# Layer-0 attention heads: the mask of the diagonal blocks' maxima moved from TensorE to VectorE

## The chip, the cores and the metric

The kernel runs on one core of a Trainium2 chip. The metric is the device time of one execution in microseconds (us), as the median of several executions. Five engines work side by side and meet only through semaphores: TensorE (PE in the profile; its weight loads are PEld), VectorE (DVE), ScalarE (ACT), GpSimd (POOL) and SyncE (SP), which issues the transfers.

## The reference, cut to what matters

Two transformer layers run over a batch of 8 sequences of 512 tokens, 128 wide. Layer 0 has 16 heads of width 8 with relative positions. `_relative_shift` pads the position scores with one zero column and reshapes, so that the score of query i and key j comes from one of two places, by the side of the diagonal on which j lies:

```python
content = jnp.einsum('bihd,bjhd->bhij', q + u_bias, k)
pos = jnp.einsum('bihd,jhd->bhij', q + v_bias, p)
pos = _relative_shift(pos)
attn = jax.nn.softmax((content + pos) * scale, axis=-1)
head = jnp.einsum('bhij,bjhd->bihd', attn, v).reshape(B, S, Dm)
```

The softmax needs the largest score of each row ahead of the exponentials. Layer 1 is a causal attention with 16 half-width heads. Both layers end in a feed-forward part. The change touches layer 0's heads only.

## The kernel before, in words

The stage "layer-0 heads" takes 32 groups (`NG`), each of four heads (`GH`) of one sequence. A row of 512 keys is cut into four blocks of 128 (`NB`). Each group g passes through four steps, which run shifted against one another: while group g's exponentials are taken, the maxima of group g+1 are found, and groups g+2 and g+3 are prepared (rotation and projection of their position scores).

**The maxima.** A group has 20 units, u0 to u19, five for each head. Units 0 to 3 of a head (`ib < NB`) take a block of 128 queries against all 512 keys: one or two matmuls write a PSUM bank with scores that are right on one side of the diagonal block. The fifth unit (u4, u9, u14, u19) takes the other side's scores of the four diagonal blocks, 128 keys each: four matmuls (L983), and a fifth (L985), the identity times `mask_up4`, that adds a mask of 0 and a large negative number to all 512 columns. VectorE reduces each unit. For the first four it is one fused instruction, `tensor_tensor_reduce` (L1106), which adds `mask_main` and keeps the maximum in `row_max`; the profile shows it as `CUSTOM_DVE_ANT_0`, followed by a `DVE_READ_ACCUMULATOR2_ANT`. For the fifth it is one plain `tensor_reduce` (L1110) over four blocks of 128, into `row_max_diag`. When all 20 are done, `max_pad` (L1114) takes the larger of the two, TensorE turns it (`turn`, L993), and VectorE negates it (L1120) for the next group's exponentials.

**The banks.** The units share three PSUM banks (`front_bank`) with the projections (L958, `project`), the rotations (L947, `rotate`) and the turn. They are used in the order of the list `FRONT`:

```python
FRONT = ([("max", 1, u) for u in range(6)] + [("proj", 2, 1)] + [("max", 1, u) for u in range(6, N_MAX)]
         + [("rot", 3, 0), ("rot", 3, 1), ("turn", 1, 0)] + [("rot", 3, u) for u in range(2, N_ROT)]
         + [("proj", 3, 0)])
```

Entry number n uses bank n mod 3, so TensorE can write an entry only when the entry three places before it has been read (`front_free`). u5 waits in this way for u2, the projection behind u5 for u3, u6 for u4, u12 for u9, u13 for u10; the two rotations behind u19 wait for u17 and u18, and the turn for `max_pad`.

**The order on each engine** is written out by hand. TensorE's period has 16 slots s: in each of the first ten are two units of maxima and then an exponential's scores (`exp_unit`, L999 and L1001). Behind s = 2's units is the projection of group g+2; behind s = 3, 7, 11 and 15 the scores of a diagonal block (`exp_diag`) and, behind those, the product with the values (`values`, L1035), which waits for GpSimd's cut of the same probabilities (`cut`, ending in L1203). At s = 10 come two rotations, at s = 11 the turn and two more, and so on; s = 15 has the second projection, whose eviction by ScalarE (L1245) the next period's u0 waits for. VectorE's period is: the 20 maxima, `max_pad`, a rotation (L1094, two instructions), the negation, three rotations. GpSimd's is: a cut, the splitting of the projected scores (L1181, L1183, after ScalarE's evictions L1245 and L1247), two cuts, two additions (L1171), a cut, two additions. The first six and the last eight groups are written out; those between run in a loop of six.

Of the kernel before, what the change touches and what calls it, by code (L numbers as in the profile page):

```python
# [30 lines left out]
ALU = mybir.AluOpType  # L31
ACT = mybir.ActivationFunctionType
AX_X = mybir.AxisListType.X

P = 128
# [3 lines left out]
NB = S // P  # L39
# [15 lines left out]
MAX_ROW = KM + KC  # L55
K_BUFS = 3
LOW, UP = (2, 1), (0, 2)
# [15 lines left out]
def build(nc, a, out):  # L73
    with ExitStack() as ctx:
        def sb(name, shape, dt=F32, scope=ctx):
            return scope.enter_context(nc.sbuf_tensor(name, shape, dt))
# [27 lines left out]
        identb = sb("identb", [P, P], BF16)  # L104
# [3 lines left out]
        mask_up4 = sb("mask_up4", [P, S], BF16)  # L108
# [215 lines left out]
        def hsb(name, shape, dt=F32):  # L324
            return sb(name, shape, dt, heads_scope)
# [5 lines left out]
        qx = [hsb(f"qx{i}", [MAX_ROW + 1, 2, GH, S], BF16) for i in range(K_BUFS)]  # L331
        kt3 = [hsb(f"kt3_{i}", [MAX_ROW + 1, 3, GH, S], BF16) for i in range(K_BUFS)]
# [9 lines left out]
        row_max, row_max_diag = hsb("row_max", [P, GH, NB]), hsb("row_max_diag", [P, GH, NB])  # L342
        max_pad = hsb("max_pad", [P, NB, P], BF16)
        neg_max = hsb("neg_max", [P, S], BF16)
        junk = [hsb(f"junk{i}", [P, S], BF16) for i in range(3)]
# [35 lines left out]
        class Count:  # L381
# [7 lines left out]
            def at(self, value):  # L389

                return value + self.credit
# [389 lines left out]
        h0_max_ready, h0_max_used, h0_padded = Count("h0_max_ready"), Count("h0_max_used"), Count("h0_padded")  # L781
# [20 lines left out]
        def front_place(kind, off, u):  # L802

            return FRONT_AT[(kind, off, u)] % RING
# [135 lines left out]
        def h0_t(pe):  # L940
# [26 lines left out]
            def max_unit(g, k, times, u):  # L967
                n, h, ib = g + 1, u // (NB + 1), u % (NB + 1)
                dst = front_free(pe, g, "max", 1, u)
                if u == 0:  # L970
                    pe.wait_ge(h0_qk_loaded[k].sem, h0_qk_loaded[k].at(32 * (times + 1)))
                    pe.wait_ge(h0_built[k].sem, h0_built[k].at(BUILD * (times + 1)))
                if ib < NB:
                    i0, w = ib * P, (ib + 1) * P
                    mm = nc.tensor.matmul(dst[:, 0:w], qx[k][0:MAX_ROW, 0, h, i0:w], kt3[k][0:MAX_ROW, LOW[ib // 2], h, 0:w],
                                          start=True, stop=True, skip_group_check=True)
                    if w < S:
                        mm = nc.tensor.matmul(dst[:, w:S], qx[k][0:MAX_ROW, 1, h, i0:w], kt3[k][0:MAX_ROW, UP[ib // 2], h, w:S],  # L978
                                              start=False, stop=True, skip_group_check=True)
                else:  # L980
                    for t in range(NB):
                        cols = slice(t * P, (t + 1) * P)
                        nc.tensor.matmul(dst[:, cols], qx[k][0:MAX_ROW, 1, h, cols], kt3[k][0:MAX_ROW, UP[t // 2], h, cols],  # L983
                                         start=(t == 0), stop=False, skip_group_check=True)
                    mm = nc.tensor.matmul(dst[:, :], identb[:, :], mask_up4[:, :], start=False, stop=True, skip_group_check=True)  # L985
                mm.then_inc(h0_max_ready.sem, 1)

            def turn(g):
# [75 lines left out]
            for n in range(3):  # L1064
                for h in range(GH):
                    rotate(n - 3, 3, n % 2, n // 2, h)
                project(n - 3, 3, 0)
                if n == 0:
                    project(-2, 2, 1)
                if n == 1:  # L1070
                    project(-1, 2, 1)
                    pe.wait_ge(h0_init, H0_INIT)
                    for u in range(N_MAX):
                        max_unit(-1, 0, 0, u)
                    turn(-1)
# [10 lines left out]
        def h0_v(v):  # L1086
            ve = nc.vector

            def rotation(n, h):
                for x, (dst, table) in enumerate(((rot_c, rot_cos), (rot_s, rot_sin))):  # L1090
                    if x == 0:
                        v.wait_ge(h0_added.sem, h0_added.at(GH * n + h - 1))
                    v.wait_ge(h0_rot_ready.sem, h0_rot_ready.at(N_ROT * n + 2 * h + x + 1))
                    ve.tensor_tensor(dst[h % 2][:, :], front_bank[front_place("rot", 3, 2 * h + x)][:, :], table[:, :],  # L1094
                                     ALU.mult).then_inc(h0_rot_used.sem, 1)

            def maxima(n):
                for u in range(N_MAX):
                    h, ib = u // (NB + 1), u % (NB + 1)
                    ring = front_place("max", 1, u)  # L1100
                    src = front_bank[ring]
                    due = at(v, h0_max_ready, N_MAX * n + u + 1)
                    v.wait_ge(h0_init, H0_INIT)
                    v.wait_ge(h0_max_ready.sem, due)
                    if ib < NB:
                        ve.tensor_tensor_reduce(out=junk[ring][:, :], in0=src[:, :], in1=mask_main[:, ib, :], scale=1.0, scalar=-3.0e38,  # L1106
                                                op0=ALU.add, op1=ALU.max, accum_out=row_max[:, h, ib:ib + 1]
                                                ).then_inc(h0_max_used.sem, 1)
                    else:
                        ve.tensor_reduce(row_max_diag[:, h, :], src[:, :].rearrange("p (t j) -> p t j", t=NB), AX_X,  # L1110
                                         ALU.max).then_inc(h0_max_used.sem, 1)
                v.wait_ge(h0_max_used.sem, h0_max_used.at(N_MAX * (n + 1)))
                v.wait_ge(h0_turned.sem, h0_turned.at(n))
                ve.tensor_tensor(max_pad[:, :, 0:P:32].rearrange("p t h -> p h t"), row_max[:, :, :], row_max_diag[:, :, :],  # L1114
                                 ALU.max).then_inc(h0_padded.sem, 1)

            def negate(n):
                v.wait_ge(h0_turned.sem, h0_turned.at(n + 1))
                v.wait_ge(h0_neg_sent.sem, h0_neg_sent.at(SENT * n))
                ve.tensor_scalar(neg_max[:, :], front_bank[front_place("turn", 1, 0)][:, :], -1.0, None,  # L1120
                                 ALU.mult).then_inc(h0_negated.sem, 1)

            def period(g, ahead=4):
                if ahead >= 1:
                    maxima(g + 1)
                if ahead >= 3:
                    rotation(g + 3, 0)
                if ahead >= 1:
                    negate(g + 1)
                if ahead >= 3:  # L1130
                    for h in range(1, GH):
                        rotation(g + 3, h)

            def clear_rows(i):
                for rows in (slice(32, 64), slice(64, 96)):
                    ve.memset(qvs[i][rows], 0.0).then_inc(h0_rows, 1)
                    ve.memset(wps[i][rows], 0.0).then_inc(h0_rows, 1)

            clear_rows(0)
            clear_rows(1)  # L1140
            ve.memset(max_pad[:, :, :], 0.0).then_inc(h0_init, 1)
            ve.memset(a_f32[:, :, :, :], 0.0).then_inc(h0_init, 1)
            for x in range(2):
                ve.tensor_copy(kt3[0][0:KM, x], tab_hi[0:KM, x * HALF:x * HALF + S].unsqueeze(1).broadcast_to([KM, GH, S])
                               ).then_inc(h0_init, 1)
            ve.tensor_copy(kt3[0][0:KM, 2, :, 0:HALF], tab_hi[0:KM, S:S + HALF].unsqueeze(1).broadcast_to([KM, GH, HALF])
                           ).then_inc(h0_init, 1)
            ve.tensor_copy(kt3[0][0:KM, 2, :, HALF:S], tab_hi[0:KM, 0:HALF].unsqueeze(1).broadcast_to([KM, GH, HALF])
                           ).then_inc(h0_init, 1)
            v.wait_ge(h0_init, H0_INIT)  # L1150
            for n in range(3):
                for h in range(GH):
                    rotation(n, h)
                if n == 1:
                    maxima(0)
                    negate(0)
            for g in range(GROUP_LOOP):
                period(g)
            with v.Fori(1, GROUP_ROUNDS) as r:
                for j in range(GROUP_LOOP):  # L1160
                    period(GROUP_LOOP * r + j)
            for g in range(GROUP_LOOP * GROUP_ROUNDS, NG):
                period(g, ahead=min(4, NG - 1 - g))
# [1402 lines left out]
```

## Time and profile before

| | us |
|---|---|
| median of 3 runs | 2500.25 (2499.66 to 2503.45) |
| the profiled execution, its own time | 2501.16 |
| its span, first to last instruction | 2499.4 |
| TensorE busy (share of the span) | 1980.2 (79%) |
| VectorE busy | 1402.6 (56%) |
| ScalarE busy | 1161.6 (46%) |
| GpSimd busy | 823.4 (33%) |
| first and last `max_pad` of the heads stage, start | 369.7 and 1188.4 |

Busy times are sums over stages with different limits, and TensorE's matmuls overlap, so its busy share is no measure of how near it is to its peak. A change in one stage is read from that stage's own rows: what each engine was doing, and which wait ended last.

### The profile page before, as it was taken

What the parts mean: (1) busy time and instruction counts of PE and PEld (TensorE: products, weight loads), DVE (VectorE), ACT (ScalarE), POOL (GpSimd) and SP (SyncE); (2) the same over time, 40 slices, a digit from 0 to 9 for tenths busy, and PEclk for the clock granted to TensorE, in tenths of its full rate; (3) what the DMA queues carried; (4) which work ended last, traced back from release to release, by engine and by line L of the source; (5) the groups of instructions that cost most, each with busy time, mean ns of one, the idle gap of its engine ahead of it and who ended that gap; (6) DMA issues with size and microseconds to landing.
All of it is one profiled execution on the core that took longest, in us unless ns stands there. A gap on an engine that the chain in (4) does not pass through costs nothing.

```text
span 2499.4 us, 42298 instructions
## 1 busy us (share of the span) xinstructions
PE 1980.2 (79%) x12378; PEld 1001.9 (40%) x12378; DVE 1402.6 (56%) x3387; ACT 1161.6 (46%) x2094; POOL 823.4 (33%) x941
## 2 busy tenths in 40 slices
PE   2645159999999999999489999999983898983666
PEld 1222015555555555555234444444431444441222
DVE  2644256766766676766234343443424888885673
ACT  1423044544444444545245545556441666663444
POOL 1222236766666666776211222212223000000000
PEclk9767559999999999999789999999995999997888
DMA  4344345555555455554111312233213333332110
GB/s 173 114 147 144 135 102 103 102 117 109 110 108 109 96 121 110 104 117 84 48 57 62 104 45 90 72 102 103 80 47 84 86 82 83 88 78 72 59 59 26
DMA packets 159930, 233.44 MB, mean 93 GB/s; under 512 B 21708, under 2 KB 97366, under 8 KB 158358
## 3 DMA queue, kind: packets, MB, share of 16 engines
q1 hardware_dynamic: 159766, 231.45, 36.4%
q8 instruction: 79, 1.29, 0.2%
q14 instruction: 85, 0.70, 0.1%
HBM read 121.31 MB, written 76.20 MB: 79 GB/s over the span
## 4 chain that ended last, share of the span: by engine, by line
PE 53%; DVE 12%; issue 11%; SPq 7%; POOL 6%; ACT 6%; DMA 4%; DVEq 1%; POOLq 0%; ACTq 0%
PE max L1747 10%; SPq L375 5%; PE exp L958 3%; PE outsum L1968 3%; PE maxdiag L1035 3%; PE max L999 2%; PE max L1001 2%; DMA qs_d<-part_q 2%; PE max L1938 2%; POOL prob L1203 2%; PE exp L1726 1%; PE exp L947 1%; PE expdiag L1726 1%; PE expdiag L1727 1%; PE exp L1728 1%
## 5 line engine op out<-in xcount | busy, mean ns | idle before, releaser
L1106 DVE CUSTOM_DVE_ANT_0 junk<-exp,mask_main 128x512 bf16<-128x512 f32 x320 | 212.7, 687 | 186.3 <-PE exp L978 151.5
L1265 ACT ACTIVATE prob<-max 128x512 f32<-128x512 f32 x320 | 187.4, 597 | 278.1 <-PE max L1001 275.4
L1747 PE MATMUL max<-hid,down_w 128*128 128x512 f32 x640 | 294.4, 604 | 4.1 <-ACT hid L1677 3.3
L1001 PE MATMUL max<-qx,kt 113*128 113x128 bf16 (+1 forms) x1184 | 216.6, 242 | 0.0
L999 PE MATMUL max<-kx,tx 128*128 128x128 bf16 (+1 forms) x1184 | 215.5, 243 | 0.0
L1171 POOL TENSOR_TENSOR a_full<-rot_c,rot_s 128x512 f32<-128x512 f32 x128 | 161.4, 1272 | 157.4 <-DVE rot_s L1094 157.2
L1644 POOL TENSOR_TENSOR moe<-moe,term 128x512 f32<-128x512 f32 x64 | 81.4, 1272 | 352.3 <-DVE term L1543 344.9
L1747 PEld LDWEIGHTS max<-hid,down_w 128*128 128x128 f32 x640 | 121.7, 193 | 151.4 <-issue 129.8
L1265 ACT ACTIVATE prob<-expdiag 128x512 f32<-128x512 f32 x192 | 115.7, 603 | 138.6 <-PE expdiag L1001 138.6
L425 ACT ACTIVATE ln_squared<-ln_centered 128x512 f32<-128x512 f32 x48 | 30.2, 630 | 292.6 <-DVE ln_centered L442 292.6
L1203 POOL TENSOR_TENSOR prob<-prob,prob_diag 128x512 f32<-128x512 f32 x128 | 162.5, 1269 | 10.7
L2013 DVE CUSTOM_DVE_ANT_0 junk_h<-max,mask_main 128x256 bf16<-128x256 f32 (+3 forms) x352 | 160.3, 482 | 6.5 <-PE max L1938 4.8
L1677 ACT ACTIVATE hid<-exp,up_b 128x512 f32<-128x512 f32 x160 | 103.6, 687 | 127.0 <-PE exp L1728 126.7
L1106 DVE CUSTOM_DVE_ANT_0 junk<-expdiag,mask_main 128x512 bf16<-128x512 f32 x192 | 131.5, 685 | 45.2 <-PE expdiag L978 43.4
L2079 ACT ACTIVATE prob_h<-expdiag 128x512 f32<-128x512 f32 (+3 forms) x256 | 112.2, 439 | 83.6 <-PE expdiag L1958 82.7
L1035 PE MATMUL maxdiag<-prob,val 128*32 128x512 f32 x1024 | 136.4, 604 | 12.2 <-POOL prob L1203 12.1
L2079 ACT ACTIVATE prob_h<-exp 128x512 f32<-128x512 f32 (+3 forms) x256 | 101.3, 435 | 80.4 <-PE exp L1958 76.3
L947 PE MATMUL exp<-qvs,wps 96*128 96x512 bf16 x192 | 75.7, 405 | 72.2 <-DMA wps<-ws_d 55.5
L1001 PEld LDWEIGHTS max<-qx,kt 113*128 113x128 bf16 x1184 | 116.4, 98 | 27.6 <-issue 0.8
L1938 PE MATMUL max<-k_h,q_h 96*128 96x256 bf16 (+3 forms) x352 | 86.8, 306 | 46.2 <-DMA val_h<-vx_d 31.1
L999 PE MATMUL expdiag<-kx,tx 128*128 128x128 bf16 (+1 forms) x608 | 119.7, 247 | 0.2 <-DMA nm_d<-neg_max 0.2
L999 PEld LDWEIGHTS max<-kx,tx 128*128 128x128 bf16 x1184 | 116.1, 98 | 9.0 <-ACT prob L1265 1.0
(309 smaller groups left out, 4657.5 us busy)
## 6 DMA issues: line engine op xcount, KB each, us to landing
kt<-ks_d SPq DMA_DIRECT2D x32, 576.0 KB, 8.3
vx_d<-vx SPq DMA_DIRECT2D x16, 1024.0 KB, 4.9
qx<-a_hi SPq DMA_DIRECT2D x128, 128.0 KB, 4.2
o_d<-out_sb SPq DMA_DIRECT2D x64, 256.0 KB, 2.1
w_all<-w_d SPq DMA_DIRECT2D x8, 2048.0 KB, 10.0
qs_d<-part_q SPq DMA_DIRECT2D x96, 128.0 KB
ks_d<-part_k SPq DMA_DIRECT2D x96, 128.0 KB
qx<-qs_d SPq DMA_DIRECT2D x32, 384.0 KB, 5.0
```

The costliest lines, as they stand in the source:

```text
L375: sp.dma_start(groups(dst, b)[:, slot * DH:(slot + 1) * DH].rearrange("g d (h n) -> g (d h) n", h=GH), parts[order[slot]][:, :]).then_inc( ...
L999: nc.tensor.matmul(dst[:, cols], tx[:, c0:c0 + P], kx[k][:, h, f, a0:a1], start=start, stop=False, skip_group_check=True)
L1001: return nc.tensor.matmul(dst[:, cols], kt3[k][0:MAX_ROW + 1, (UP if up else LOW)[f], h, j0:j0 + P], qx[k][0:MAX_ROW + 1, up, h, i_lo:i_hi ...
L1035: mm = nc.tensor.matmul(out_bank0[32 * h:32 * h + 32, :], val[par][:, jb, h, :], prob[(k + jb) % 3][:, h, :], start=(jb == 0), stop=(jb == ...
L1106: ve.tensor_tensor_reduce(out=junk[ring][:, :], in0=src[:, :], in1=mask_main[:, ib, :], scale=1.0, scalar=-3.0e38, op0=ALU.add, op1=ALU.ma ...
L1171: eng.tensor_tensor(a_full[:, h], rot_c[h % 2][:, :], rot_s[h % 2][:, :], ALU.add).then_inc(h0_added.sem, 1)
L1203: eng.tensor_tensor(blk, blk, dia, ALU.add).then_inc(h0_cut.sem, 1)
L1265: nc.scalar.activation(prob[(k + jb) % 3][:, h, :], exp_ring[((GH + 1) * jb + h) % 3][:, :], ACT.Exp, scale=SCALE).then_inc(h0_exp_used.se ...
L1747: mm = nc.tensor.matmul(out_ap, down_w[:, EXPERTS[i], c, :], hid[i % 2][:, c, :], start=(c == 0 and i != 1), stop=(c == HC - 1 and i != 0))
L1938: nc.tensor.matmul(dst[:, 0:w], q_h1[k][0:KP, h, i0:w], k_h1[k][0:KP, h, 0:w], start=True, stop=True).then_inc(h1_max_ready.sem, 1)
L2013: ve.tensor_tensor_reduce(out=junk_h1[m % MAX_BANKS][:, 0:w], in0=src[:, 0:w], in1=mask_main[:, NB - 1, S - w:S], scale=1.0, scalar=-3.0e3 ...
L2079: nc.scalar.activation(prob_h1[jb][:, h, :], exp_ring1[u % EXP_BANKS][:, jb * P:S], ACT.Exp, scale=SCALE).then_inc(h1_exp_used.sem, 1)
```

## The change

The fifth unit's mask is no longer added by TensorE: the matmul L985 goes, and the last of the four block matmuls signals instead. VectorE no longer uses one plain maximum over four blocks but four fused instructions, each on one block of 128 columns, which add the block's part of `mask_up4` and keep the maximum in one column of `row_max_diag`. The last of the four signals.

```diff
                     for t in range(NB):
                         cols = slice(t * P, (t + 1) * P)
-                        nc.tensor.matmul(dst[:, cols], qx[k][0:MAX_ROW, 1, h, cols], kt3[k][0:MAX_ROW, UP[t // 2], h, cols],
-                                         start=(t == 0), stop=False, skip_group_check=True)
-                    mm = nc.tensor.matmul(dst[:, :], identb[:, :], mask_up4[:, :], start=False, stop=True, skip_group_check=True)
+                        mm = nc.tensor.matmul(dst[:, cols], qx[k][0:MAX_ROW, 1, h, cols], kt3[k][0:MAX_ROW, UP[t // 2], h, cols],
+                                              start=(t == 0), stop=True, skip_group_check=True)
                 mm.then_inc(h0_max_ready.sem, 1)
...
                     else:
-                        ve.tensor_reduce(row_max_diag[:, h, :], src[:, :].rearrange("p (t j) -> p t j", t=NB), AX_X,
-                                         ALU.max).then_inc(h0_max_used.sem, 1)
+                        for t in range(NB):
+                            blk = slice(t * P, (t + 1) * P)
+                            last = ve.tensor_tensor_reduce(out=junk[ring][:, blk], in0=src[:, blk], in1=mask_up4[:, blk], scale=1.0,
+                                                           scalar=-3.0e38, op0=ALU.add, op1=ALU.max,
+                                                           accum_out=row_max_diag[:, h, t:t + 1])
+                        last.then_inc(h0_max_used.sem, 1)
```

## Rows read from the trace of the kernel before

**Rows 1.** Busy time by stretch: PE, PEld, DVE, ACT, POOL, TensorE's clock, transfers.

```profile
1000.00:1100.00 100.00, 95.25 (x862) 55.53 (x856) 69.79 (x176) 50.02 (x93) 73.45 (x92) 1.00 0.54 111
```

**Rows 2.** VectorE in order of time, one written-out group: start, duration, line, operation.

```profile
1072.24 0.69 DVE L1106 CUSTOM_DVE_ANT_0 junk<-exp,mask_main 128x512 bf16<-128x512 f32 x1 [3.38 <-PE exp L978]
...
1074.09 0.69 DVE L1106 CUSTOM_DVE_ANT_0 junk<-exp,mask_main 128x512 bf16<-128x512 f32 x1
...
1079.97 0.69 DVE L1110 TENSOR_REDUCE row_max_diag<-exp 128x4 f32<-128x512 f32 x1
...
1085.65 0.69 DVE L1106 CUSTOM_DVE_ANT_0 junk<-expdiag,mask_main 128x512 bf16<-128x512 f32 x1 [1.35 <-PE expdiag L978]
...
1087.49 0.69 DVE L1110 TENSOR_REDUCE row_max_diag<-expdiag 128x4 f32<-128x512 f32 x1
1088.21 0.23 DVE L1114 TENSOR_TENSOR max_pad<-row_max,row_max_diag 128x16 bf16<-128x16 f32 x1
...
1098.24 0.69 DVE L1106 CUSTOM_DVE_ANT_0 junk<-exp,mask_main 128x512 bf16<-128x512 f32 x1 [3.38 <-PE exp L978]
```

**Rows 3.** TensorE in order of time, the same group.

```profile
1073.90 0.38 PE L985 MATMUL exp<-mask_up,identb 128*128 128x512 bf16 x1
1074.22 0.23 PE L975 MATMUL expdiag<-kt,qx 112*128 112x128 bf16 x1
...
1074.83 1.09 PE L958 MATMUL exp<-a_full,proj_w 128*64 128x256 f32 x8 [0.22 <-DVE row_max L1106]
...
1081.32 0.39 PE L975 MATMUL expdiag<-kt,qx 112*128 112x512 bf16 x1
...
1083.65 0.22 PE L1001 MATMUL expdiag<-qx,kt 113*128 113x128 bf16 x1
1084.12 1.06 PE L1035 MATMUL maxdiag<-prob,val 128*32 128x512 f32 x8 [0.25 <-POOL prob L1203]
...
1088.20 0.27 PE L1001 MATMUL expdiag<-qx,kt 113*128 113x256 bf16 x1
1088.59 0.38 PE L993 MATMUL expdiag<-identb,max_pad 128*128 128x128 bf16 x4
...
1089.64 0.39 PE L947 MATMUL exp<-qvs,wps 96*128 96x512 bf16 x1 [0.21 <-DVE rot_s L1094]
```

**Rows 4.** GpSimd in order of time, the same group: the end of its first cut.

```profile
1082.79 1.27 POOL L1203 TENSOR_TENSOR prob<-prob,prob_diag 128x512 f32<-128x512 f32 x1
```

**Rows 5.** Groups by line and shape: count, busy us, mean ns, idle before and releaser.

```profile
L1106 DVE CUSTOM_DVE_ANT_0 junk<-exp,mask_main 128x512 bf16<-128x512 f32 x320 | 212.7, 687 | 186.3 <-PE exp L978 151.5 <-PE exp L975 34.7
...
L1110 DVE TENSOR_REDUCE row_max_diag<-exp 128x4 f32<-128x512 f32 x96 | 65.9, 686 | 2.1 <-PE exp L985 2.1
...
L985 PE MATMUL exp<-mask_up,identb 128*128 128x512 bf16 x96 | 37.8, 394 | 0.0
...
L2013 DVE CUSTOM_DVE_ANT_0 junk_h<-max,mask_main 128x128 bf16<-128x128 f32 x96 | 27.6, 288 | 4.8 <-PE max L1938 3.8
```

**Rows 6.** VectorE in order of time in layer 1's heads: the same fused instruction, several widths.

```profile
1934.19 0.28 DVE L2013 CUSTOM_DVE_ANT_0 junk_h<-max,mask_main 128x128 bf16<-128x128 f32 x1
1934.40 0.08 DVE L2013 DVE_READ_ACCUMULATOR2_ANT row_max<- 128x1 f32 x1
1934.40 0.42 DVE L2013 CUSTOM_DVE_ANT_0 junk_h<-max,mask_main 128x256 bf16<-128x256 f32 x1
...
1935.30 0.69 DVE L2013 CUSTOM_DVE_ANT_0 junk_h<-max,mask_main 128x512 bf16<-128x512 f32 x1
...
1936.03 0.21 DVE L2020 CAST max_pad<-row_max 128x16 bf16<-128x16 f32 x1
```

**Rows 7.** VectorE in order of time, one group of the loop.

```profile
740.91 0.69 DVE L1110 TENSOR_REDUCE row_max_diag<-expdiag 128x4 f32<-128x512 f32 x1
741.63 0.23 DVE L1114 TENSOR_TENSOR max_pad<-row_max,row_max_diag 128x16 bf16<-128x16 f32 x1
```

**Rows 8.** The chain of waits, the same loop group: start, us, what.

```profile
740.23 0.22 PE expdiag L985
```

## The prediction

> **What bounds the kernel now.** First the busy time by stretch, in the middle of the heads stage [rows 1]: in 100 us TensorE is busy for 95.25 at a granted clock of 1.00 (the 2.4 GHz level), VectorE for 69.79, GpSimd for 73.45. That looks like a stage bound by TensorE, from which a matmul is taken. The second view corrects it: the engines in order of time, one group from u0 to the next u0. VectorE starts u0 at 1072.24 and the next group's at 1098.24, so a period is 26.00 us [rows 2]. In it TensorE waits several times, and I asked of each wait what it ends on [rows 3]:
>
> - The projection behind u5 starts at 1074.83, released by VectorE's `row_max`: u3, begun at 1074.09 [rows 2], ends at 1074.78.
> - The product with the values starts at 1084.12, released by GpSimd's cut, which ends at 1082.79 + 1.27 = 1084.06 [rows 4]. TensorE's matmul ahead of it started at 1083.65 and holds the engine for 0.06 (128 columns), so TensorE waited 1084.12 - 1083.71 = 0.41 us.
> - The turn starts at 1088.59. TensorE was free at 1088.20 + 0.11 and waited 0.28 for `max_pad`. The rotation behind waits for VectorE again (0.21 idle at 1089.64).
>
> Between the last two VectorE runs without a gap: u16 at 1085.65, u17, u18, then u19's plain maximum at 1087.49, `max_pad` at 1088.21 [rows 2]. So the loop that sets the period is: ScalarE's eviction, u0 to u3 on VectorE, the projection, ScalarE's eviction, GpSimd's splitting and cut, the product with the values, u16 to u19 on VectorE, `max_pad`, the turn, the rotations, the second projection, the next eviction. Of the four diagonal units only u19 lies on it, and with VectorE's instruction, not TensorE's mask.
>
> **The change part by part.**
>
> *Removed: 128 mask matmuls* (4 units in 32 groups). One is listed at 394 ns [rows 5], but that counts its pipeline; in the chain of waits it takes 0.22 us before the next matmul goes [rows 8]. So TensorE is freed of 4 x 0.22 = 0.88 us in a group, 128 x 0.22 = 28 us in all. Where do they go?
>
> - u4: the mask starts at 1073.90 and lets go at 1074.12; u5 starts at 1074.22, held by u2's bank, and the projection at 1074.83, held by u3 [rows 3]. VectorE's u0 to u3 don't move, so neither does the projection: nothing is gained.
> - u9 and u14: the time from here to the product with the values ends in the 0.41 us of waiting for GpSimd, whose splitting and cut hang on the projection just named. A gain only lengthens that wait.
> - u19: TensorE comes to the turn 0.22 earlier and waits for `max_pad` as much longer.
>
> So I cost the removed matmuls at nothing. The cover is VectorE at u2, u3 and u19, and GpSimd at the values; without any cover it would be 28 us.
>
> *Added: four fused maxima for one plain one.* The shape exists in layer 1's heads, 128x128 at 288 ns [rows 5], and there one sees the pitch: begun at 1934.19, the next fused instruction begins at 1934.40, so 0.21, where 512 columns take 0.61 (1935.30, and 0.08 of the accumulator's reading that overlaps) [rows 6]. The plain maximum is followed by the next instruction after about 0.61 too (0.61 is also the fused one's pitch here: u16 to u19 start within 1.84, three pitches [rows 2]). Four blocks at 0.21 are 0.84, so a diagonal unit costs VectorE 0.23 more. At the end it is measured to `max_pad`: today it starts 0.72 after u19's maximum, in a written-out group and in the loop alike [rows 2, 7]. After the change three pitches of 0.21 and the last instruction's way: the fused 512-column one in layer 1 lets a dependent one go 0.73 after its start [rows 6], of which 0.61 - 0.21 = 0.40 are the extra columns, so 0.33 for 128. That makes 0.63 + 0.33 = 0.96, and with the hundredth that rounding hides **0.25 more**.
>
> Where does it lie?
>
> - u4: VectorE is later for u4 and u5 alone, and then waits for TensorE through the projection. Hidden.
> - u9: u12 waits for its bank, and u13 for u10 behind it; u13's wait is there already today (1081.32 [rows 3]), so TensorE moves by 0.25 from here to the product with the values: 1083.71 becomes 1083.96, still ahead of 1084.06. Hidden, with 0.10 to 0.16 left. If the 0.25 were 0.45, the rest would show.
> - u14: read behind u13, nobody waits for it until u17, beyond the product with the values. Hidden.
> - u19: nothing covers it. `max_pad`, the turn, the two rotations that wait for VectorE, and by TensorE's order all that follows, the second projection and the next u0, come 0.25 later.
>
> The wait on `h0_max_ready` is still one per unit, and no transfer or queue is moved: SyncE sends the negated maxima as before, 0.25 later within a period that is as much longer. ScalarE and GpSimd have the same instructions.
>
> At this place a rule speaks against the change more strongly. The Trainium skill, "VectorE: DVE Perf Modes", section "The TRN2 errata", counts a VectorE instruction from PSUM as 120 cycles and one per column, at 0.96 GHz, and advises tiles of 512 or more, since many small ones pay the fixed part each time. As an estimate from that page: 4 x 258 ns against 658 ns, 0.37 more for a unit, and a sum of 2513 by it. The trace bears out the direction, and with 0.08 a smaller fixed part in the pitch (0.21 and 0.61) [rows 6].
>
> *The sum.* There are 31 groups with a turn in their period: 31 x 0.25 = 7.75 us. Ahead of the first, a single round of 20 maxima stands alone without exponentials, with VectorE one instruction behind the other: between 0 and 4 x 0.25, of which I take all, 1.0. The profiled execution took 2501.16, and 8.75 more is 2509.9. The median of the runs is 0.9 below that execution: **2509 us**.
>
> The bounds of the unknowns. The trace has no four 128-column instructions in a row. From below, at the pitch of 0.21, they cost 0.23; from above, with no overlap at all and the accumulator read in between, 4 x (0.288 + 0.083) = 1.48 [rows 5, 6] against 0.69, 0.8 more. I take the pitch, since it is seen on the very instruction. For the mask, the gain is between 0 and 28 us; I take 0, since at each of its four places a wait on another engine ends later.
>
> **The rivals.**
>
> - *The blocks don't overlap.* Were they to follow one another at their full 288 ns, a unit would take 1.15 instead of 0.69: 0.47 more at u19, and 0.06 more at the values, where the cover is 0.41. 31 x 0.53 + 1.9 is 18 us: 2519; at the upper bound of 0.8 it is 31 x (0.8 + 0.39) + 3, or 2540. For it: small instructions in a row aren't in the trace. Against it: a 128-column one let the next go after 0.21 with the accumulator read beside it [rows 6]. Chance 0.14.
> - *The two cancel.* VectorE's 0.25 at u19 is recovered where TensorE bounds the rest of the period: TensorE comes early to the rotations and VectorE finishes them while it works on exponentials. Then the time is 2498 to 2504. Against it: the rotation behind the turn waits for VectorE today [rows 3]. Chance 0.18.
> - *TensorE was the bound, and the kernel gets faster.* The chain of waits does run over the mask at u19 in a loop group [rows 8], and the 95 busy in 100 [rows 1] agree. If the turn were waiting on TensorE and not on `max_pad`, the 0.22 there would be gained in 31 groups: 7 us, 2493; with all four masks it is 28, 2472. It decides if u16 to u19 have gaps on VectorE. Against it: `max_pad` starts 0.72 after u19's maximum in that loop group as well [rows 7], and in the written-out group it ends 0.15 ahead of the turn, which TensorE could have begun 0.28 earlier [rows 2, 3]. The chain picks one of two near-equal paths. Chance 0.13.
>
> **How the numbers follow.** My forecast has 0.55, with a range of its own from 2504 to 2514 (0.1 more or less on the values' cover or on a block row is 3 us in 31 groups; the loop's return adds a few). What this kernel's measurement can tell from no change is about 0.2%, 5 us. Faster by more takes the third rival, 0.13; within it, nearly all of the second and a little of mine, 0.19; slower, the rest, 0.68. The range that holds 8 in 10 takes in the second rival and the lower part of the first: 2497 to 2516.
>
> **What would show it.** After the change VectorE should show rows of 128x128 at 0.21 pitch on L1110's successor, 512 of them; `max_pad` 0.96 to 0.97 after the first block of u19; the period 26.25 where it was 26.00; the product with the values still released by GpSimd, with some 0.16 of waiting left; the projection behind u5 still released by VectorE's `row_max` at the same distance from u0. I am wrong if the pitch is nearer to 0.3, if the values' wait is used up, or if the turn follows `max_pad` no more closely than now.

## The result, and the profile after

| | before, us | after, us |
|---|---|---|
| median of 4 runs each | 2499.95 (2498.52 to 2503.45) | 2550.15 (2546.57 to 2551.35) |
| the profiled execution, its own time | 2501.16 | 2546.57 |

The kernel is slower: the ratio of the times is 1.0192, with a 95% interval from 1.0175 to 1.0209. That is 50 us by the medians and 45.4 by the two profiled executions (the one after is the shortest of its four). The forecast was 2509, with a range up to 2516; it has the right sign and misses by 41 us.

The first question is in which stage the time lies. A line's own view gives an instruction's count, its shortest, median and longest duration in ns, and its first and last start. `max_pad` is written once per group in both heads stages, so two of its lines cut the execution into five parts. In the kernel before:

```profile
L1114 DVE TENSOR_TENSOR max_pad<-row_max,row_max_diag x32: 227/228/231, 369.7 to 1188.4; 128x16 bf16<-128x16 f32 x32
...
L2020 DVE CAST max_pad<-row_max x32: 206/208/246, 1922.9 to 2256.4; 128x16 bf16<-128x16 f32 x32
```

The same two lines of the kernel after:

```profile
L1117 DVE TENSOR_TENSOR max_pad<-row_max,row_max_diag x32: 227/228/232, 369.2 to 1200.6; 128x16 bf16<-128x16 f32 x32
...
L2023 DVE CAST max_pad<-row_max x32: 206/208/240, 1934.0 to 2301.3; 128x16 bf16<-128x16 f32 x32
```

With the starts to a hundredth, as the order of time has them:

| part | before | after | more |
|---|---|---|---|
| up to the first `max_pad` of layer 0's heads | 369.74 | 369.24 | -0.50 |
| layer 0's heads, 31 periods | 818.65 | 831.40 | +12.75 |
| between the two heads stages | 734.48 | 733.32 | -1.16 |
| layer 1's heads, 31 periods | 333.56 | 367.35 | **+33.79** |
| the rest | 244.73 | 245.26 | +0.53 |
| sum | 2501.16 | 2546.57 | +45.41 |

Three quarters of the loss lie in layer 1's heads, whose code the change doesn't touch.

**Layer 0's heads** first, since the prediction is about them. VectorE in order of time, in the written-out group of [rows 2]:

```profile
1083.11 0.69 DVE L1105 CUSTOM_DVE_ANT_0 junk<-exp,mask_main 128x512 bf16<-128x512 f32 x1 [3.38 <-PE exp L978]
...
1098.35 0.28 DVE L1111 CUSTOM_DVE_ANT_0 junk<-expdiag,mask_up 128x128 bf16<-128x128 f32 x1
1098.56 0.08 DVE L1111 DVE_READ_ACCUMULATOR2_ANT row_max_diag<- 128x1 f32 x1
1098.56 0.28 DVE L1111 CUSTOM_DVE_ANT_0 junk<-expdiag,mask_up 128x128 bf16<-128x128 f32 x1
...
1098.77 0.28 DVE L1111 CUSTOM_DVE_ANT_0 junk<-expdiag,mask_up 128x128 bf16<-128x128 f32 x1
...
1098.98 0.28 DVE L1111 CUSTOM_DVE_ANT_0 junk<-expdiag,mask_up 128x128 bf16<-128x128 f32 x1
...
1099.31 0.23 DVE L1117 TENSOR_TENSOR max_pad<-row_max,row_max_diag 128x16 bf16<-128x16 f32 x1
...
1109.34 0.69 DVE L1105 CUSTOM_DVE_ANT_0 junk<-exp,mask_main 128x512 bf16<-128x512 f32 x1 [3.39 <-PE exp L978]
```

The blocks of u19 follow one another after 0.21, with the accumulator read beside the next; `max_pad` starts 0.96 after the first (0.72 before); u0 to u0 is 26.23 (26.00 before). TensorE in the same group, to be set against [rows 3]:

```profile
1085.70 1.09 PE L958 MATMUL exp<-a_full,proj_w 128*64 128x256 f32 x8 [0.21 <-DVE row_max L1105]
...
1094.76 0.22 PE L1000 MATMUL expdiag<-qx,kt 113*128 113x128 bf16 x1
1094.97 1.06 PE L1034 MATMUL maxdiag<-prob,val 128*32 128x512 f32 x8
...
1099.05 0.27 PE L1000 MATMUL expdiag<-qx,kt 113*128 113x256 bf16 x1
...
1099.69 0.38 PE L992 MATMUL expdiag<-identb,max_pad 128*128 128x128 bf16 x4 [0.36 <-DVE max_pad L1117]
```

The projection starts 2.59 after u0, as before (1074.83 - 1072.24); the product with the values waits 1094.97 - 1094.76 - 0.06 = 0.15, where it was 0.41. The turn stands 0.36 for `max_pad` by the view; counted as the prediction counts it, 1099.69 - 1099.05 - 0.11 = 0.53, where it was 0.28. Over 28 of the 31 periods the price is 0.24 on average, 6.7 us together. The first period is 0.8 shorter (it takes between 25.7 and 27.1 in the ten profiles of this case). The other two hold the return of the loop (the jump from its end to its start): 33.99 and 33.64 where they took 29.67 and 31.15: 6.8 more, of which 0.5 are the price of two groups and 6.3 are new. 6.7 - 0.8 + 6.8 is the 12.75, to the rounding.

**Layer 1's heads** also run in a loop: six rounds of four groups, with five returns. Before, all periods of the loop take 10.57 to 10.86. After, the five with a return take 16.60, 16.96, 16.64, 16.82 and 16.66, where they took 10.57: 5 x 6.2 = 31 us. (Two more periods in each round are 0.2 and 0.35 longer; that makes the rest, some 3 us, and what they wait for I didn't find.) VectorE in order of time at such a return, after:

```profile
2023.62 0.69 DVE L2030 COPY q_h<-neg_max 4x2048 bf16<-4x2048 bf16 x1
2026.86 0.29 DVE L2016 CUSTOM_DVE_ANT_0 junk_h<-max,mask_main 128x128 bf16<-128x128 f32 x1 [2.55 <-issue]
2029.00 0.08 DVE L2016 DVE_READ_ACCUMULATOR2_ANT row_max<- 128x1 f32 x1 [1.84 <-issue]
2029.28 0.42 DVE L2016 CUSTOM_DVE_ANT_0 junk_h<-max,mask_main 128x256 bf16<-128x256 f32 x1 [0.20 <-issue]
```

And before, the same place:

```profile
2012.06 0.69 DVE L2027 COPY q_h<-neg_max 4x2048 bf16<-4x2048 bf16 x1
2012.83 0.29 DVE L2013 CUSTOM_DVE_ANT_0 junk_h<-max,mask_main 128x128 bf16<-128x128 f32 x1
```

"Issue" is time in which the engine waited for nothing that the profile shows: no semaphore, no data. VectorE stands twice, 2.55 and 1.84, around a single instruction, where before the loop came back in 0.08. I read it as an engine without instructions, and the queues that bring the instructions bear this out. The page of the profile lists two of them (packets, MB, share). In the three experiments below in which only TensorE's code differs from the kernel before, q14 keeps its 85 packets; in the one in which only VectorE's differs, q8 keeps its 79. So VectorE's instructions come by q14 and TensorE's by q8. q14, before, then after:

```profile
q14 instruction: 85, 0.70, 0.1%
```

```profile
q14 instruction: 116, 0.95, 0.1%
```

31 packets of about 8 KB more. The rest of a return's 6.2 is TensorE's: it stands 3.8 for VectorE's maxima and then runs slower. Its row at this return, after:

```profile
2029.14 0.92 PE L1941 MATMUL max<-k_h,q_h 96*128 96x512 bf16 x2 [3.81 <-DVE row_max L2016]
```

The same stretch, from shortly before the return, by busy time (the columns of [rows 1]), before and after:

```profile
2012.00:2024.00 12.00, 10.50 (x95) 4.95 (x92) 10.02 (x40) 7.18 (x19) 0.00 (x0) 1.00 0.32 76
```

```profile
2023.00:2035.00 12.00, 7.38 (x51) 3.13 (x52) 6.12 (x24) 4.88 (x12) 0.00 (x0) 0.72 0.01 3
```

TensorE's granted clock is 0.72 over these 12 us, where it was 1.00 (the 2.4 GHz level): with the standstill of 3.8 us a part of them went by at the lower level, 1.2 GHz (0.50 from 2027 to 2033).

### The profile page after: what moved, and what is told of

Its sections match the earlier page's. It is cut to its first block, busy times and chain, and to the rows that moved or that the text cites. A ratio compares the mean times of both kernels' runs of the same rounds, so it can differ in the third digit from the quotient of the medians.

```text
span 2544.8 us, 42906 instructions
## 1 busy us (share of the span) xinstructions
PE 1974.7 (78%) x12218; PEld 990.2 (39%) x12250; DVE 1435.4 (56%) x4283; ACT 1159.3 (46%) x2094; POOL 822.1 (32%) x941
## 4 chain that ended last, share of the span: by engine, by line
PE 55%; DVE 16%; issue 11%; SPq 7%; ACT 5%; DMA 4%; POOL 1%; DVEq 1%; ACTq 0%; POOLq 0%
PE max L1750 9%; SPq L375 5%; PE maxdiag L1034 4%; PE exp L958 3%; PE outsum L1971 3%; DVE junk L1105 3%; PE max L998 3%; PE max L1000 2%; PE exp L975 2%; DMA qs_d<-part_q 2%; PE max L1941 2%; DVE junk L1111 2%; PE expdiag L998 2%; PE expdiag L1729 1%; PE exp L1730 1%
```

## The experiments

**What was to be told apart.** Theory A: the price of the change itself is the 7 to 9 us of the groups; the rest comes from where the loops' code now stands. The change makes VectorE's program longer: a diagonal unit has 7 more instructions (4 fused ones and 4 readings of the accumulator for 1), 20 rounds of maxima are written in the code ahead of layer 1, each with 4 such units, so 560 instructions, or 2 x 256 + 48. Layer 1's loop has 287 on VectorE by a count of the program. TensorE's program becomes shorter: 7 rounds ahead of its heads loop lose 4 matmuls each, 28 in all. The Trainium skill, "Runtime: NRT & Kernel Launch", section "Instruction fetch mechanics", says that an engine's instructions are refilled in blocks of 256, of which most engines hold two, and that a taken branch to a block which isn't held has to wait for a fetch. By that rule a loop of 287 fits in two blocks from some starts and not from others, and only the 48 would count. Whether the case bears this out is for kernels 1 and 2 below. The rivals: the change slows layer 1 in another way (a later arrival, heat and TensorE's clock, transfers), and layer 0's 12.75 is the price of the VectorE instructions, or of lost cover behind the mask.

**1. The kernel before, its code shifted by 48.** Nothing of the change; 48 idle VectorE instructions behind the heads stage, each a clearing of one number.

```diff
             for g in range(GROUP_LOOP * GROUP_ROUNDS, NG):
                 period(g, ahead=min(4, NG - 1 - g))
+            for i in range(48):
+                ve.memset(junk[0][0:1, i:i + 1], 0.0)
```

> The kernel before, with 48 one-element memsets at the end of VectorE's program of layer 0's heads, where VectorE has no work left. The change adds 560 instructions to VectorE's program ahead of layer 1, and 560 is 2 x 256 + 48. Theory A (where layer 1's loop stands in VectorE's program, counted in blocks of 256, decides whether its return to the top is free): layer 0's heads stay as before, layer 1's loop pays some 6 us at each return as in the changed kernel, 34 us in all: 2534, between 2528 and 2540. Theory B (the loss in layer 1 comes from the change's work): 2500, as before.

Measured: 2533.55 (2532.01 to 2540.14), ratio to before 1.0133 [1.0109, 1.0156]. The layer-0 heads are not touched; layer 1's heads take 368.1, as in the changed kernel:

```profile
L2022 DVE CAST max_pad<-row_max x32: 206/208/210, 1918.0 to 2286.1; 128x16 bf16<-128x16 f32 x32
```

VectorE at the same return shows the same picture, in the order of time:

```profile
2007.39 0.69 DVE L2029 COPY q_h<-neg_max 4x2048 bf16<-4x2048 bf16 x1
2010.88 0.29 DVE L2015 CUSTOM_DVE_ANT_0 junk_h<-max,mask_main 128x128 bf16<-128x128 f32 x1 [2.81 <-issue]
2012.88 0.08 DVE L2015 DVE_READ_ACCUMULATOR2_ANT row_max<- 128x1 f32 x1 [1.71 <-issue]
```

and the page the same queue:

```profile
q14 instruction: 110, 0.90, 0.1%
```

That is 25 packets more than before for five returns, about five for each. So 32 us of the loss need nothing of the change but the length of its code.

**2. The changed kernel, its code shifted on to a multiple of 256.** The whole change, and 208 of the same idle instructions: 560 + 208 = 768 = 3 x 256.

```diff
+            for i in range(208):
+                ve.memset(junk[0][0:1, i:i + 1], 0.0)
```

> The changed kernel with 208 one-element memsets at the same place, so that 768 = 3 x 256 instructions are added to VectorE's program ahead of layer 1. Theory A: layer 1's heads return to the time of before, 33.8 us less: 2513, between 2509 and 2517; layer 0's heads stay at 26.24 a group. Theory B: 2547 to 2551, as the changed kernel.

Measured: 2517.88 (2516.61 to 2522.34), ratio 1.0068 [1.0047, 1.0088]: by the medians of two sets of runs 32 us shorter than the change without them, with more instructions. Layer 1's heads are back to 333.2:

```profile
L2025 DVE CAST max_pad<-row_max x32: 206/207/583, 1935.6 to 2268.8; 128x16 bf16<-128x16 f32 x32
```

The queue q14 has 93 packets, 8 more than before for 768 more instructions. Both directions agree with theory A: the place of the loop decides. They don't show that the rule of the Trainium skill is the reason. Counted from the program's first instruction, layer 1's loop starts some 40 instructions behind a multiple of 256 before the change and some 90 behind one after it, and from both places 287 instructions lie within two blocks; the rule fits only if the blocks begin elsewhere, which nothing here shows. The result lies a little above what was expected. Of the 5 us by which its profiled execution (2517.78) exceeds the expected 2513, 3.7 against the changed kernel lie behind layer 1's heads, a part that takes 244.6 to 249.1 in the ten profiles without an order that I can see, and 1.4 in layer 0's heads. There the returns of the loop stay as long as in the changed kernel (34.61 and 34.27, where they took 29.67 and 31.15 before). VectorE's padding stands behind that loop and can't have moved it; TensorE's code was the next suspect.

**3. The mask's matmul alone taken out.** TensorE as in the change, VectorE with its plain maximum as before. This leaves the mask of the diagonal blocks out of the maxima; the instructions and their order are else the same.

```diff
-                    mm = nc.tensor.matmul(dst[:, :], identb[:, :], mask_up4[:, :], start=False, stop=True, skip_group_check=True)
```

> The kernel before without the mask matmul, and with its plain maximum: the mask of the diagonal blocks is left out, so the maxima are taken over columns that should not count. VectorE's program is unchanged. Theory A (the mask matmul lies beside other waits): a written-out group stays at 26.00 us; the total is 2500 if the loop's return is not touched, and up to 2507 if taking instructions from TensorE's program moves its loop as well (the changed kernel lost 6.4 us at its two returns). Theory B (TensorE bounds the heads): 0.22 to 0.88 us less for a group, 2472 to 2493.

Measured: 2508.44 (2503.43 to 2515.41), ratio 1.0028 [1.0015, 1.0040], just above the 2507 that was allowed for. 28 us of TensorE's time are gone and the kernel is not faster but slightly slower. In its order of time VectorE's u0 stands 25.99 after the last one, as before:

```profile
405.56 0.69 DVE L1105 CUSTOM_DVE_ANT_0 junk<-exp,mask_main 128x512 bf16<-128x512 f32 x1 [3.39 <-PE exp L978]
...
431.55 0.69 DVE L1105 CUSTOM_DVE_ANT_0 junk<-exp,mask_main 128x512 bf16<-128x512 f32 x1 [3.38 <-PE exp L978]
```

The two periods with the return take 34.20 and 34.30, together 7.7 more than before. The other 29 take 757.4 against 757.8: 0.5 us for 128 matmuls. So the removed mask was covered at all four places, and what TensorE's shorter program changes is the return of its loop. The waits around the first return (engine and line, waited for, total, times, longest), in the kernel before

```profile
PE exp L975 <- issue: 2.5, 1, 2.5
```

and without the mask:

```profile
PE exp L958 <- issue: 3.5, 1, 3.5
PE exp L975 <- issue: 2.3, 1, 2.3
```

Before, TensorE stands once for instructions, at u0; now a second time, at the projection some slots on. (At the second return the trace names VectorE for the second standstill: VectorE stands 3.08 for "issue" ahead of u3's maximum, and the projection 3.39 for VectorE. VectorE's code and its 85 packets are as before, so its instructions came late there, not more often; why isn't known.) The other instruction queue has two packets more, one for each return; before, then without the mask:

```profile
q8 instruction: 79, 1.29, 0.2%
```

```profile
q8 instruction: 81, 1.33, 0.2%
```

The changed kernel has the same two standstills and the same 81 packets, and its clock is lower behind them: 0.79 over 16 us, where the kernel before has 0.90 over the 17 around its return (0.89 over the same 16). By busy time, after and then before:

```profile
696.00:712.00 16.00, 10.66 (x74) 7.03 (x74) 5.99 (x23) 3.51 (x8) 5.36 (x9) 0.79 0.37 66
```

```profile
695.00:712.00 17.00, 13.96 (x126) 9.03 (x122) 10.27 (x29) 6.96 (x14) 9.76 (x15) 0.90 0.44 72
```

**4 and 5. Is it the loop's place or the loop's length?** Both leave parts of the mask out of the maxima. In one kernel it is kept ahead of TensorE's loop (so the loop begins where it did) and left out from the loop on; in the other it is left out ahead of the loop (so it begins 28 matmuls earlier) and kept from there (`masked` is the opposite of the line below).

```diff
+                masked = isinstance(g, int) and g < GROUP_LOOP
...
-                    mm = nc.tensor.matmul(dst[:, :], identb[:, :], mask_up4[:, :], start=False, stop=True, skip_group_check=True)
+                    if masked:
+                        mm = nc.tensor.matmul(dst[:, :], identb[:, :], mask_up4[:, :], start=False, stop=True, skip_group_check=True)
```

> The kernel before, with the mask matmul kept in the first round of maxima and in the first six groups, and left out from the loop on (there the maxima run over columns that should not count). TensorE's loop begins at the same place in its program as before. Theory A (what the run without any mask matmul lost at the loop's two returns, 34.2 and 34.3 us where 29.7 and 31.2 were, is set by where the loop begins in TensorE's program): the two periods are 29 to 31 us again, the others 26.00 to 26.7, total 2500. Theory B (what the loop holds sets it): 34 us again, 2508.

> The other half: the mask matmul left out in the first round and the first six groups, kept from the loop on. The loop holds what it held before, and begins 28 matmuls earlier in TensorE's program. Theory A: the two periods with a return are 34 us, total 2507. Theory B: 29 to 31 us, 2500.

Measured: kept ahead of the loop 2502.50 (2495.48 to 2507.40), ratio 1.0008 [0.9991, 1.0024], returns 29.81 and 29.08; dropped ahead of it 2509.27 (2504.27 to 2518.12), ratio 1.0026 [1.0010, 1.0042], returns 33.60 and 34.43. The waits of the first around its return:

```profile
PE exp L976 <- issue: 2.7, 1, 2.7
```

and of the second:

```profile
PE expdiag L979 <- issue: 3.0, 1, 3.0
PE exp L976 <- issue: 2.4, 1, 2.4
```

The place decides: a loop that begins 28 matmuls earlier stands twice, even with all of its masks, and q8 has 81 packets; kept at its place it has 79. A loop 24 matmuls shorter at the old place stands once and, with the mask gone in most groups, still gains nothing. Over all the profiles, the two returns together take 67.6 to 69.0 in the five kernels whose loop begins earlier, and 57.9 to 60.8 in the three where it doesn't.

**6. The change for three of the four heads.** u4, u9 and u14 as in the change, u19 as before (TensorE keeps its mask, VectorE its plain maximum), and 92 idle instructions (420 + 92 = 2 x 256), so that layer 1's loop stands as it stood. The price of the first three units would show here if it weren't hidden.

```diff
-                    else:
+                    elif h == GH - 1:
                         ve.tensor_reduce(row_max_diag[:, h, :], src[:, :].rearrange("p (t j) -> p t j", t=NB), AX_X,
                                          ALU.max).then_inc(h0_max_used.sem, 1)
+                    else:
+                        for t in range(NB):
+                            ...
...
+            for i in range(92):
+                ve.memset(junk[0][0:1, i:i + 1], 0.0)
```

> The change for the first three heads' diagonal units (u4, u9, u14), with u19 as in the kernel before, and 92 memsets at the end of VectorE's program of layer 0's heads, so that 420 + 92 = 512 instructions are added ahead of layer 1. Theory A (only u19's maximum lies on the path): a written-out group takes 26.00 us as before, layer 1 as before, and the total is 2500 plus what the loop's return costs, 2499 to 2507. Theory B (each slower unit counts on VectorE): 3 x 0.06 to 3 x 0.24 us more for a group, 2506 to 2523.

Measured: 2511.07 (2507.99 to 2515.39), ratio 1.0040 [1.0024, 1.0057], above the expectation. The groups do what was expected: TensorE's turns in order of time are 26.00 apart, as before the change,

```profile
1070.86 0.38 PE L994 MATMUL expdiag<-identb,max_pad 128*128 128x128 bf16 x4
...
1096.86 0.38 PE L994 MATMUL expdiag<-identb,max_pad 128*128 128x128 bf16 x4
```

and layer 1's heads take 333.8. What was missed is again the heads loop, which begins 21 matmuls earlier: its returns take 34.6 and 34.4, 8 us more than before. Of the change's 0.24 in a group, none comes from the first three units; by elimination u19 carries it. (u19 alone was not tried.)

**7 and 8. Both kernels with the heads loop written out.** No return is left in layer 0's heads, and the padding (87 idle instructions in the kernel before, 215 in the changed one) keeps layer 1's loop at the old place within 256 (to some 6 instructions). The difference between the two is then the price of the change itself.

```diff
-GROUP_ROUNDS = 4
+GROUP_ROUNDS = 1
...
-            with v.Fori(1, GROUP_ROUNDS) as r:
+            for r in range(1, GROUP_ROUNDS):
...
+            for i in range(87):
+                ve.memset(junk[0][0:1, i:i + 1], 0.0)
```

> The kernel before with all 32 groups of layer 0's heads written out, no loop, and 87 memsets at the end of VectorE's program there, so that layer 1's loop stands at the same place modulo 256 as before. Theory: no return, so 3.4 + 4.9 us less; and the 18 groups of the loop take 26.00 instead of 26.18 to 26.68, 0.37 on average, 6.6 us less: 2485, between 2482 and 2490. Rival (a longer program costs as much in its loading): 2498 or more.

> The changed kernel with all 32 groups written out, and 215 memsets, so that layer 1's loop stands at the same place modulo 256. Theory: every group takes 26.24, so 31 x 0.245 = 7.6 us more than the kernel before written out: 2493; this is the change's own price without its loops. Rival (the change costs more by itself): over 2500.

Measured: the kernel before 2485.76 (2481.75 to 2487.96), ratio 0.9928 [0.9903, 0.9952]; the changed one 2495.10 (2492.43 to 2500.19), ratio 0.9978 [0.9963, 0.9993]. The lines of `max_pad` of the first and of the second:

```profile
L1114 DVE TENSOR_TENSOR max_pad<-row_max,row_max_diag x32: 227/230/231, 370.5 to 1173.3; 128x16 bf16<-128x16 f32 x32
```

```profile
L1117 DVE TENSOR_TENSOR max_pad<-row_max,row_max_diag x32: 227/228/232, 371.3 to 1180.9; 128x16 bf16<-128x16 f32 x32
```

802.8 against 809.7: **6.9 us** in the heads, in periods of 25.97 to 26.00 (but for the first, the last and two of 26.3) and of 26.22 to 26.25 (but for the first and the last); 9.3 by the medians of five and ten runs, which spread over 6 and 8 us. The change, cleared of its code's place, costs 7 to 9 us. The kernel before without its heads loop beats both kernels of this case, the one by 15 us (2500.84 on the same chip), the other by some 64: its returns are gone (29.67 and 31.15 against 26, some 9 us), and the other groups of the loop, which took 26.18 to 26.68, take nearly all 25.98.

**The sum nearly closes.** The change itself 9.3 (kernels 7 and 8), TensorE's loop 6.5 (kernel 3), VectorE's layer-1 loop 31.6 (kernel 1), all by medians, the last two against 2501.94 for the kernel before: 47.4 of the 50.2. The three come from different sets of runs, each with a spread of 6 to 12 us, so the 2.8 that are left can't be told from nothing.

## Why the prediction was wrong, point by point

- **The bound, right.** The period was held by VectorE at u19 and not by TensorE, busy for 95 in 100 [rows 1]. Kernel 3 takes the 28 us of masks away and the groups stay at 25.99.
- **The removed matmuls gain nothing, right as to the groups**, for the same reason. At u19 the way was another: TensorE doesn't come to the turn 0.22 earlier but only 0.02 (15.94 after u0, where it was 15.96), as the second of the two rotations ahead of it now waits 0.16 for VectorE's maximum u18, where it waited for nothing. Wrong as to the program: taking them out also moves TensorE's loop by 28 matmuls, and its two returns become some 6 to 8 us longer than in the kernel before.
- **The price of a unit, right.** Pitch 0.21, `max_pad` after 0.96, a period 0.24 longer where 0.25 was said; the values still wait 0.15 where 0.16 was said. The estimate of 0.37 for a unit from the Trainium skill ("VectorE: DVE Perf Modes", section "The TRN2 errata") had the direction; the trace shows two thirds of it.
- **u4, u9, u14 hidden, u19 not: right**, the first three by kernel 6, u19 by elimination.
- **The first round alone, +1.0: nearly right.** From its u0 to `max_pad` it takes 13.57 where it took 12.72, 0.85 more. The first `max_pad` still comes 0.5 earlier, because this round began 1.3 earlier in that execution (355.68 against 357.02); the ten profiles begin it between 355.6 and 357.8.
- **The sum, wrong.** It is the step that failed. It added the groups' price to the time before and so took all other code to run as before: "31 x 0.25 = 7.75", "the loop's return adds a few" as all there was on returns, and "no transfer or queue is moved", where q14 brings 31 packets more and q8 two. Two terms were missing: +6.3 at the returns of layer 0's loop and +33.8 in layer 1's heads. The prediction asked of each edit what it costs on its engine at its place, and not what its number of instructions does to the place of the loops behind it.
- **The rivals.** "The blocks don't overlap" would have given 2519 to 2540, nearest of the three to what came, but for a wrong reason: the pitch refutes it. "The two cancel" and "TensorE was the bound" are refuted by the periods and by kernel 3.
- **A sign that was badly chosen.** The prediction called itself wrong if the turn followed `max_pad` no more closely than before. It doesn't: 0.38 from start to start in both (1088.59 - 1088.21 and 1099.69 - 1099.31). TensorE had already been waiting for `max_pad`, so the distance could not shrink, and this sign says nothing against the mechanism.

The trace of before had a warning. The periods with the heads loop's return already took 29.67 and 31.15 where the others, but for the first and the last, took 26.0 to 26.7, and the chain of waits put the loss down to "issue" there. That layer 1's loop would begin to pay could not be read there: its periods with a return took 10.57, no more than those of its written-out groups (10.58 and 10.59).

What stays open: at which start exactly layer 1's loop begins to stand, and whether 256 is the number that counts: only 0 and 48, and shifts at or near multiples of 256, were tried, and these would look the same for blocks of 128, 64 or 32. A version with that loop written out wasn't tried.

## What to carry to other kernels

Where a program has loops, count the instructions that an edit adds or removes on each engine, in written code and not in executions, and ask which loops stand behind them: an edit's place in the code can cost more than its work. Look for "issue" at the loop returns and for the packets of the instruction queue; to tell such a loss from an edit's own, put idle instructions into the old kernel, or fill the new one up to the old place, and compare again. And a busy engine need not be the bound: 28 us taken from an engine that is 95% busy gave half a microsecond in the groups.

## What the runs showed of the hardware

- A return at which VectorE stands for instructions costs it 4.3 to 4.5 us in two pieces (2.54 to 2.81 and 1.71 to 1.98, over the ten returns of the changed kernel and kernel 1), and about five packets of 8 KB. In layer 1's heads it costs the changed kernel 6.2 on average; TensorE's granted clock is 0.72 over the 12 us around it.
- 48 idle instructions cost the kernel before 32 us; 208 of them took 32 us away from the changed one.
- TensorE too: one standstill of 2.1 to 2.8 at each return of the heads loop, and by a shift of 21 to 28 matmuls a second of 2.6 to 3.6, with one more packet of q8 (some 16 KB each). Where the second stands moves with the shift: at the projection behind u5 in the changed kernel and kernel 3 (28 matmuls earlier), at u5 in kernel 5 (28, but longer rounds), at u4 in kernel 6 (21).
- Four fused maxima of 128 columns from PSUM run at a pitch of 0.21, though each is listed with 0.28 and a reading of the accumulator with 0.08; the readings overlap.
